# Recommender tower: look-up choices four steps later, left-over rows later, dense parts in three blocks

## The chip, the core and the metric

The kernel runs on one core of a Trainium2 chip (trn2). The metric is the device time of one execution in microseconds (us). The core has five engines, each with its own queue of instructions in a fixed order: TensorE (PE in the profile, its weight loads PEld), VectorE (DVE), ScalarE (ACT), GpSimd (POOL) and SyncE (SP), which here only issues DMAs. They wait for each other through semaphores.

## The reference, cut to what matters

Batch 2048, 39 id fields, embeddings of 16 numbers. A row of each field's table is taken by id, two layers of a compressed interaction network (CIN) are built on the 39 vectors, summed over the 16 dimensions, and three dense layers follow.

```python
e = jnp.stack([tbl_0[ids[:, 0]], ..., tbl_38[ids[:, 38]]], axis=1)      # [2048, 39, 16]
X0 = Xi = e
for W in [W0, W1]:                                                       # [39*39, 128], [39*128, 128]
    z = jnp.einsum('bmd,bnd->bdmn', X0, Xi)
    z = z.reshape(z.shape[0], z.shape[1], M0 * Xi.shape[1])
    Xi = jnp.einsum('bdp,po->bod', z, W)
    res.append(Xi)
z = jnp.sum(jnp.concatenate(res, axis=1), axis=-1)                       # [2048, 256]
h = jnp.concatenate([z, dense_ctx], axis=1)                              # [2048, 272]
h = jnp.maximum(h @ W_top1 + b_top1, 0.0)
h = jnp.maximum(h @ W_top2 + b_top2, 0.0)
y = h @ W_top3
```

21 of the tables have 1000 or 1250 rows, the others up to 125000. All data are float32.

## The kernel before

The batch is cut into 16 tiles of 128 samples, a tile into two blocks of 64 samples (block 2T is tile T's even one, 2T+1 its odd one), and a block into 12 steps: six pairs of slots, each for two halves of 32 samples. Blocks run one after another; beside the steps of a tile, its successor is prepared. Each engine's program walks the same blocks and steps, and the tables of constants in L94 to L107 say at which step of its own walk an engine does a side task. Since each queue is ordered, these constants are the schedule.

**Embeddings of a tile.** GpSimd gathers most fields from HBM with one indirect DMA each (L381), `emb` having room for four tiles. The first fields are looked up instead, in batches of 4 or 3 fields (LOOK_BATCHES): SP loads the ids broadcast over partitions (`load_wide`), ScalarE makes the distance of each id to a partition's range (`take_distance`, L398), VectorE a one-hot of it (`make_high`, L599), TensorE multiplies it with the tables (`look`, L705), and VectorE masks and sums the result (`choose`, L612 and L619). TILE_BATCHES gives the batches of each tile: 6 for tile 0, 5 for tile 1, 2 (eight fields) for the others. `batch_at` gives the place of a batch: `*_AT` entries under 12 are steps of the odd block before the tile's predecessor's even block, entries from 12 on steps of that even block. Tile 1's five batches are done in block 0, two steps apart.

**Turning.** In the odd block before the tile, ScalarE copies the rows at steps 0, 0, 1, 2 (`repeat_rows`, L415) and writes them to HBM (`write_rows`); TensorE transposes a quarter of the dimensions at each of steps 2 to 5 (`turn`, L690) into the one bank `turn_bank`; ScalarE copies each quarter out (`store_cols`, L438). `read_rows` reads the rows back in another layout (`x0t`), from which `fill_diagonal` (L460) makes `diag`. The bank is shared by look-ups, turns and the dense layers (`TOP_STEPS`).

**First CIN layer.** SP copies shifted rows of `cols` into three slots (`rotate`, L309, 10 DMAs a block) and the left-over rows into `left_in` (L317, 6 DMAs). VectorE multiplies two slots a step (`multiply`, L582) into one of four buffers `pairs` and the left-overs once a block (`multiply_left`, L590); TensorE multiplies with the weights (`cin1`, L720; `cin1_left`, L731). After steps 10 and 11 ScalarE copies the two halves out (`store_x1`).

**Second CIN layer.** `sum_moments` (L744) sums x1 against `diag` at two steps of the next block, `store_moments` (L451) copies it out, and `cin2` (L757) multiplies three fields a step, from step 9 of the tile's successor's even block on. `store_sums` and `store_cin2` put a tile's result in `res_sb`.

**Top.** For each 256 samples two hidden layers and the result run at steps 1 and 3 of even blocks: the first hidden layer where block % 4 is 2 (L773), the second and the result where it is 0 (L782, L789). The dense inputs are split into three bf16 parts in block 2 (`round_dense` on ScalarE, L504 and L506; `subtract_dense` on VectorE, L635), five pieces each.

VectorE's loop, in which a choice stands one step behind its look-up:

```python
multiply(block, step)
if step == LEFT_PRODUCT_AT:
    multiply_left(block)
if batch_at(block, step, 3):
    choose(*batch_at(block, step, 3), turn_bank[:, :])
if batch_at(block, step, 1):
    make_high(*batch_at(block, step, 1))
```

Of the kernel before, what the change touches and what calls it, by code (L numbers as in the profile page):

```python
# [86 lines left out]
TILE_BATCHES = [6, 5] + [2] * (TILES - 2)  # L87
# [3 lines left out]
DENSE_BLOCK, DENSE_AT = 2, 2  # L91
DENSE_SPLITS = [(at - which, which) for at in range(DENSE_PIECES + 1) for which in (1, 0) if 0 <= at - which < DENSE_PIECES]

DISTANCE_AT, HOT_AT, LOOK_AT, CHOOSE_AT = (9, 15), (11, 17), (16, 19), (17, 20)  # L94
FIRST_STEP = 2
MOMENTS_AT = (3, 7)
LEFT_AT = 7
LEFT_PRODUCT_AT = 4
MASKS_AT = 8
# [5 lines left out]
CIN2_AT = 9  # L105
CIN2_STEP = 3
RESULT_AT = 10  # L107
# [7 lines left out]
def batch_at(block, step, places):  # L115


    if block == 0:
        i, off = divmod(step - (0, 0, 1, 2)[places], FIRST_STEP)
        return (1, i) if off == 0 and 0 <= i < TILE_BATCHES[1] else None  # L120
# [18 lines left out]
def tower(nc, dense_w, dense_mask, ids, looked_ids, tables, looked_tables, more_tables, last_tables, turned_rows, pair_w, w1, w_top1a, b_top1, w_top2, b_top2, w_top3,  # L139
          ident_const, mask_const, high_const, low_const, out):  # L140
    ctx = ExitStack()
    with ctx:
# [85 lines left out]
        first_look_ps = [turn_bank[:, :], cin1_ps[0][:, :], cin1_ps[1][:, :], cin2_bank[:, :], *mom_banks[2:]]  # L228
        first_turn_ps = [bank.rearrange("p (d b) -> p d b", b=TILE) for bank in (cin1_ps[0][:, :], cin1_ps[1][:, :], *mom_banks[:2])]
# [69 lines left out]
        def _(sp):  # L299
# [87 lines left out]
        def _(act):  # L387
# [108 lines left out]
            def round_dense(i, which):  # L496

                at = dense_piece(i)
                act.wait_ge(dense_loaded, 32)
                if which:  # L500

                    act.wait_ge(dense_rest, DENSE_SPLITS.index((i, which - 1)) + 1)
                if which < 2:
                    nc.scalar.copy(dense_part[:, at], dense_raw[:, at]).then_inc(dense_rounded, 1)  # L504
                else:
                    nc.scalar.copy(dense_sb[:, at], dense_raw[:, at]).then_inc(dense_ready, 1)  # L506

            def run_block(block):
                tile, odd = tile_of(block), block % TILE_BLOCKS == 1
                following = turning(block)  # L510
                for step in range(STEPS):
                    if batch_at(block, step, 0):
                        take_distance(*batch_at(block, step, 0))
                    if following:
# [15 lines left out]
                    if not odd and block and 0 <= step - MASKS_AT < STRIP_SAMPLES:  # L530
                        fill_diagonal(tile, step - MASKS_AT)
                    if block == DENSE_BLOCK and step >= DENSE_AT:
                        for which in (2, 1, 0):
                            if 0 <= step - DENSE_AT - which < DENSE_PIECES:
                                round_dense(step - DENSE_AT - which, which)
                    if odd and step == RESULT_AT and tile:
                        store_sums(tile - 1)
                        store_cin2(tile - 1)
# [5 lines left out]
                if block == 0:  # L544
                    for i in range(STRIP_SAMPLES):
                        fill_diagonal(0, i)
# [4 lines left out]
            for quarter in range(QUARTERS):  # L551
                repeat_rows(0, quarter)
# [5 lines left out]
            for chunk in range(CHUNKS - HALVES, CHUNKS):  # L558
                store_moments(chunk)
            store_sums(TILES - 1)  # L560
# [7 lines left out]
        def _(dve):  # L568
# [61 lines left out]
            def subtract_dense(i, which):  # L630

                at = dense_piece(i)
                dve.wait_ge(dense_rounded, DENSE_SPLITS.index((i, which)) + 1)
# [32 lines left out]
            nc.vector.tensor_tensor(w0_sb[:, :, :], pair_raw[:, :, 0, :], pair_raw[:, :, 1, :], ALU.add).then_inc(w0_ready, 1)  # L666

            for block in range(BLOCKS):
                for step in range(STEPS):
# [7 lines left out]
                    if block == DENSE_BLOCK and step >= DENSE_AT:  # L677
                        for which in (1, 0):
                            if 0 <= step - DENSE_AT - which < DENSE_PIECES:
                                subtract_dense(step - DENSE_AT - which, which)  # L680

        @block.tensor
        def _(pe):
# [114 lines left out]
            for quarter in range(QUARTERS):  # L798
                turn(0, quarter, first_turn_ps[quarter])
# [11 lines left out]
            for block in range(BLOCKS):  # L811
                tile, following = tile_of(block), turning(block)
                for step in range(STEPS):
# [7 lines left out]
                    if batch_at(block, step, 2):  # L821
                        following_tile, i = batch_at(block, step, 2)

                        if i == 0 and block % 4 == 2:
                            at_least(pe, hid1_done, 4 * (block // 4))
                        elif i == 0:
                            at_least(pe, y_done, block // 4 - 1)
                        if i or block == 0:

                            pe.wait_ge(chosen_done, batches_before(following_tile) + i)  # L830
# [104 lines left out]
```

## Time and profile before

| | |
|---|---|
| time, median of 3 runs | 903.15 us (902.95 to 903.96) |
| profiled execution | 902.73 us, span 900.80 us |
| TensorE busy | 786.4 us, 87% of the span |
| VectorE, ScalarE busy | 364.2 us (40%), 303.3 us (34%) |
| GpSimd busy | 475.8 us (53%), all in the first 652 us |
| mean granted TensorE clock | 0.954 of full speed |
| DMA | 97.96 MB, mean 109 GB/s |

Busy time of an engine is the time of its instructions; matmuls overlap, and their ends are modelled. The granted clock is the share of TensorE's full clock that the chip allowed. The table of waits gives, for an engine's instructions of one line, how long the engine was idle before them and what released it. The timeline lists merged instructions with the idle time ahead of them.

### The profile page before, as it was taken

The numbers are of one execution on the slowest core, as the hardware profiler recorded it, in microseconds if no ns is written. First come the engines' busy times: TensorE is split into PE (matmuls) and PEld (weight loads), VectorE is DVE, ScalarE is ACT, GpSimd is POOL, SyncE is SP. The second block draws the span as 40 slices with busy tenths as digits, with TensorE's granted clock in tenths as the row PEclk, the third lists the DMA queues.
The fourth block names the chain that finished last, engine by engine and source line by source line (L and its number), as shares of the span: only waits on it lengthen the run. The fifth ranks groups of instructions, "written<-read, shape, count | busy, mean of one in ns | idle before, by whom it ended". The sixth has DMA issues, their size and how long they took to land.

```text
span 900.8 us, 18515 instructions
## 1 busy us (share of the span) xinstructions
PE 786.4 (87%) x7758; PEld 737.7 (82%) x7758; DVE 364.2 (40%) x555; ACT 303.3 (34%) x447; POOL 475.8 (53%) x477
## 2 busy tenths in 40 slices
PE   2456868989898999999898999989898999989988
PEld 2356768889797988889897989889797988979977
DVE  3346344352534334443534334352534334352410
ACT  1303334243332433243332434243242424332231
POOL 6777777777777777777777774747400000000000
PEclk9979878999999999999899989999899999999998
DMA  7882742656375564746375563746354362625200
GB/s 199 290 168 58 117 130 22 146 101 138 96 110 138 72 153 58 174 59 151 83 115 133 76 161 30 176 68 137 95 104 131 61 164 26 156 53 121 79 1 1
DMA packets 114456, 97.96 MB, mean 109 GB/s; under 512 B 81079, under 2 KB 89423, under 8 KB 114118
## 3 DMA queue, kind: packets, MB, share of 16 engines
q1 hardware_dynamic: 33190, 82.66, 32.4%
q10 hardware_dynamic: 66048, 10.23, 11.3%
q0 software_dynamic: 15136, 3.91, 6.3%
q8 instruction: 61, 1.00, 0.5%
q14 instruction: 21, 0.17, 0.1%
HBM read 26.60 MB, written 5.12 MB: 35 GB/s over the span
## 4 chain that ended last, share of the span: by engine, by line
PE 69%; ACT 9%; issue 6%; DVE 6%; DMA 4%; SPq 4%; ACTq 1%; DVEq 0%
PE cin_ps L720 31%; PE cin_bank L757 12%; PE mom_ps L744 8%; ACT rows L415 7%; PE cin_ps L731 4%; PE turn_bank L705 4%; DVE pairs L582 3%; PE turn_bank L773 3%; PE turn_bank L782 3%; PE turn_bank L690 3%; SPq L309 2%; DMA slots<-in_looked_ids 2%; DVE chosen L612 2%; ACT cols L438 1%; DMA left_in<-cols 1%
## 5 line engine op out<-in xcount | busy, mean ns | idle before, releaser
L381 POOL DMA_INDIRECT emb<-in_tbl,ids_sb x473 | 475.6, 1005 | 167.2 <-issue 143.2
L720 PE MATMUL cin_ps<-w_sb,pairs 128*128 128x128 f32 x3072 | 414.2, 284 | 78.3 <-DVE pairs L582 78.3
L720 PEld LDWEIGHTS cin_ps<-w_sb,pairs 128*128 128x128 f32 x3072 | 383.4, 198 | 92.2 <-DVE pairs L582 77.6
L582 DVE TENSOR_TENSOR pairs<-cols,slots 128x512 f32<-128x512 f32 x192 | 129.0, 690 | 150.6 <-PE cin_ps L720 101.5
L757 PE MATMUL cin_bank<-moments,w_sb 128*128 128x128 f32 x1248 | 177.7, 281 | 0.0
L582 DVE TENSOR_TENSOR pairs<-slots 128x512 f32<-128x512 f32 x192 | 129.7, 688 | 108.1 <-PE cin_ps L720 108.1
L757 PEld LDWEIGHTS cin_bank<-moments,w_sb 128*128 128x128 f32 x1248 | 158.3, 195 | 3.1
L451 ACT COPY moments<-mom_ps 128x1280 f32<-128x1280 f32 x64 | 78.4, 1226 | 243.7 <-PE mom_ps L744 243.7
L744 PE MATMUL mom_ps<-diag,x_sb 32*128 32x80 f32 x2048 | 77.1, 290 | 1.5 <-ACT moments L451 1.5
L445 ACT COPY x_sb<-cin_ps 128x512 f32<-128x512 f32 x64 | 37.5, 586 | 116.7 <-PE cin_ps L720 115.4
L744 PEld LDWEIGHTS mom_ps<-diag,x_sb 32*128 32x128 f32 x2048 | 67.1, 197 | 9.8 <-issue 3.0
L612 DVE TENSOR_TENSOR chosen<-turn_bank,low_hot 128x512 f32<-128x512 f32 x31 | 21.4, 689 | 99.9 <-PE turn_bank L705 95.7
L415 ACT COPY rows<-emb 128x468 f32<-128x468 f32 x64 | 59.4, 1010 | 0.0
L590 DVE TENSOR_TENSOR left<-left_in 128x512 f32<-128x512 f32 x32 | 22.1, 689 | 72.3 <-DMA left_in<-cols 72.3
L705 PE MATMUL turn_bank<-looked_sb,high_hot 125*128 125x128 f32 x248 | 40.7, 315 | 11.6 <-DMA looked_sb<-in_looked_tables 11.4
L438 ACT COPY cols<-turn_bank 128x512 f32<-128x512 f32 x60 | 35.1, 585 | 42.9 <-PE turn_bank L690 32.8
L705 PEld LDWEIGHTS turn_bank<-looked_sb,high_hot 125*128 125x128 f32 x248 | 35.6, 221 | 14.8 <-DMA looked_sb<-in_looked_tables 11.4
L690 PE MATMUL turn_bank<-ident_sb,rows 128*128 128x128 f32 x240 | 37.8, 281 | 6.0 <-ACT cols L438 3.0
L731 PE MATMUL cin_ps<-w_sb,left 56*128 56x128 f32 x512 | 40.9, 304 | 0.0
L619 DVE TENSOR_REDUCE emb<-chosen 128x64 f32<-128x512 f32 (+1 forms) x39 | 39.0, 999 | 1.3
L731 PEld LDWEIGHTS cin_ps<-w_sb,left 56*128 56x128 f32 x512 | 34.3, 204 | 2.9
L599 DVE TENSOR_SCALAR high_hot<-distance 128x512 f32<-128x512 bf16 (+1 forms) x39 | 17.2, 442 | 47.6 <-ACT distance L398 39.7
(78 smaller groups left out, 314.2 us busy)
## 6 DMA issues: line engine op xcount, KB each, us to landing
slots<-cols SPq DMA_DIRECT2D x224, 156.0 KB
slots<-cols SPq DMA_DIRECT2D x64, 200.0 KB
wide_ids<-in_looked_ids SPq DMA_DIRECT2D x32, 256.0 KB, 4.3
emb<-in_tbl,ids_sb POOLq DMA_INDIRECT x473
left_in<-cols SPq DMA_DIRECT2D x64, 112.0 KB
turned_rows<-rows ACTq DMA_DIRECT2D x16, 312.0 KB
left_in<-cols SPq DMA_DIRECT2D x64, 78.0 KB
x0t<-turned_rows ACTq DMA_DIRECT2D x16, 312.0 KB
```

What stands on the lines that cost most here:

```text
L381: pool.indirect_dma_start(out=emb[:, s % 2, t, f * DIM:(f + 1) * DIM], out_offset=None, in_=tables[f], in_offset=bass.IndirectOffsetOnAxis ...
L415: nc.scalar.copy(rows[:, dims, :ROWS].rearrange("p d (a m) -> p d a m", a=PARTS), by_dim[:, dims].unsqueeze(2).to_broadcast([P, TURN, PART ...
L438: nc.scalar.copy(dst, turned_ps.rearrange("p d b -> p b d")).then_inc(cols_done, 1)
L451: nc.scalar.copy(dst.rearrange("p m (j h b) -> p m j h b", j=SUBS, h=STRIPS), mom_ps[:, :, :SUBS * MOM].rearrange("p h (j b m) -> p m j h ...
L582: nc.vector.tensor_tensor(pairs[:, n % PAIR_BUFS, :], slot[x], slot[y], ALU.mult).then_inc(pairs_done, 1)
L612: nc.vector.tensor_tensor(chosen[:, :size].rearrange("p (f x d) -> p f x d", x=low, d=DIM), look[:, :size].rearrange("p (f x d) -> p f x d ...
L690: last = nc.tensor.transpose(turned_ps[:, i, :], rows[:, quarter * TURN + i, :], ident_sb[:, :])
L705: last = mm(look_to[:, f * size:(f + 1) * size], high_hot[:HIGH, f * TILE:(f + 1) * TILE], table[:, at:at + size], start=True, stop=True)
L720: last = mm(cin1_ps[half][:, j * OUT:(j + 1) * OUT], pairs[:, n % PAIR_BUFS, j * P:(j + 1) * P], w0_sb[:, group, :], start=(group == 0 and ...
L731: last = mm(cin1_ps[half][:, j * OUT:(j + 1) * OUT], left[at, j * P:(j + 1) * P], w0_sb[at, GROUPS, :], start=False, stop=False, skip_grou ...
L744: last = mm(mom_ps[:, h, j * MOM:(j + 1) * MOM], x1_sb[strip, chunk % HALVES, j * OUT:(j + 1) * OUT], diag[strip, chunk % TILE_CHUNKS * SU ...
L757: last = mm(cin2_ps, w1_sb[:, m, :], moments[:, tile % 2, m, :], start=(m == 0), stop=(m == FIELDS - 1))
```

## The change

TILE_BATCHES[1] goes from 5 to 2, so that tile 1 looks up eight fields and gathers 31 (before: looks up 18, gathers 21); its two batches run before block 0, between the transposes of tile 0. The steps of distances, one-hots, look-ups and choices change for all later tiles, so that VectorE's choice stands four steps after TensorE's look-up in their walks. Moment sums go to steps 4 and 9, left-over rows to steps 8 (product) and 9 (matmuls), `cin2` starts at step 11, `diag` is filled at step 3 of the odd block, results are stored at step 0 of the next even block. The dense parts are rounded and subtracted one part a time over blocks 0 to 2. SP loads the wide ids ahead of the rotation. TensorE gets a wait for a tile's first choice ahead of top steps at step 1 and waits for the turned columns ahead of the first look-up.

```diff
-TILE_BATCHES = [6, 5] + [2] * (TILES - 2)
+TILE_BATCHES = [6, 2] + [2] * (TILES - 2)
-DENSE_BLOCK, DENSE_AT = 2, 2
-DENSE_SPLITS = [(at - which, which) for at in range(DENSE_PIECES + 1) for which in (1, 0) if 0 <= at - which < DENSE_PIECES]
-
-DISTANCE_AT, HOT_AT, LOOK_AT, CHOOSE_AT = (9, 15), (11, 17), (16, 19), (17, 20)
-FIRST_STEP = 2
-MOMENTS_AT = (3, 7)
-LEFT_AT = 7
-LEFT_PRODUCT_AT = 4
-MASKS_AT = 8
+DENSE_ROUND_AT = (4, STEPS + 6, 2 * STEPS + 5)
+DENSE_REST_AT = (STEPS + 1, 2 * STEPS + 3)
+
+DISTANCE_AT, HOT_AT, LOOK_AT, CHOOSE_AT = (2, 8), (7, 12), (7, 17), (11, 21)
+MOMENTS_AT = (4, 9)
+LEFT_AT = 9
+LEFT_PRODUCT_AT = 8
+MASKS_AT = 3
-CIN2_AT = 9
+CIN2_AT = 11
-RESULT_AT = 10
+RESULT_AT = 0
...
+        second_look_ps = [turn_bank[:, :], cin2_bank[:, :], *mom_banks[2:], turn_bank[:, :]]
+        bank_free = (1, 4, 5, 6, 7)
...
-                rotate(block)
                 if block % TILE_BLOCKS == 1 and tile_of(block) + 2 < TILES:
                     for i in range(2):
                         load_wide(tile_of(block) + 2, i)
+                rotate(block)
...
+                    if odd and step == MASKS_AT:
+                        for i in range(STRIP_SAMPLES):
+                            fill_diagonal(tile, i)
...
-            for quarter in range(QUARTERS):
-                repeat_rows(0, quarter)
+            for i in range(QUARTERS):
+                if i < TILE_BATCHES[1]:
+                    take_distance(1, i)
+                repeat_rows(0, i)
...
+            make_high(1, 0)
             choose(0, TILE_BATCHES[0] - 1, first_look_ps[TILE_BATCHES[0] - 1])
...
+            for i in range(1, TILE_BATCHES[1]):
+                make_high(1, i)
+                choose(1, i - 1, second_look_ps[i - 1])
+            choose(1, TILE_BATCHES[1] - 1, second_look_ps[TILE_BATCHES[1] - 1])
...
-                    if block == DENSE_BLOCK and step >= DENSE_AT:
-                        for which in (1, 0):
-                            if 0 <= step - DENSE_AT - which < DENSE_PIECES:
-                                subtract_dense(step - DENSE_AT - which, which)
+                    for which, at in enumerate(DENSE_REST_AT):
+                        if 0 <= STEPS * block + step - at < DENSE_PIECES:
+                            subtract_dense(STEPS * block + step - at, which)
...
-            for quarter in range(QUARTERS):
-                turn(0, quarter, first_turn_ps[quarter])
+            for i in range(QUARTERS):
+                if i < TILE_BATCHES[1]:
+
+                    pe.wait_ge(chosen_done, bank_free[i])
+                    look(1, i, second_look_ps[i])
+                turn(0, i, first_turn_ps[i])
...
+                        if i == 0:
+                            pe.wait_ge(cols_done, QUARTERS * following_tile)
+                        elif block % 4 == 2:
                             at_least(pe, hid1_done, 4 * (block // 4))
...
+                        if which in (0, 2) and tile + 1 < TILES:
+
+                            pe.wait_ge(chosen_done, batches_before(tile + 1) + 1)
```

## Rows read from the trace of the kernel before

**Rows 1.** Waits: engine, line, releaser; us in total, times, longest.
```profile
PE cin_ps L720 <- DVE pairs L582: 78.3, 39, 8.2
```
**Rows 2.** Windows between row copies: length, busy PE PEld DVE ACT POOL, clock, DMA, GB/s.
```profile
85.59:148.05 62.46, 45.99 (x390) 43.44 (x391) 27.12 (x41) 24.59 (x37) 47.80 (x48) 0.78 0.45 91
148.05:194.74 46.69, 42.27 (x464) 40.24 (x464) 21.17 (x32) 16.66 (x24) 36.23 (x35) 1.00 0.58 119
...
295.56:345.04 49.48, 45.93 (x484) 43.30 (x483) 21.15 (x32) 18.34 (x29) 38.21 (x38) 1.00 0.57 113
...
395.02:447.63 52.61, 49.05 (x484) 46.15 (x484) 21.14 (x32) 18.33 (x29) 40.42 (x41) 0.94 0.52 107
447.63:497.34 49.71, 46.17 (x484) 43.40 (x484) 21.14 (x32) 17.78 (x27) 38.44 (x38) 1.00 0.57 113
...
804.23:900.80 96.57, 90.66 (x902) 84.23 (x901) 23.41 (x35) 28.01 (x45) 0.00 (x0) 0.96 0.22 50
```
**Rows 3.** Timeline, TensorE, 427 to 444: start, length, line, [idle before <- releaser].
```profile
427.67 1.16 PE L705 MATMUL turn_bank<-looked_sb,high_hot 125*128 125x128 f32 x8
...
431.59 2.70 PE L720 MATMUL cin_ps<-w_sb,pairs 128*128 128x128 f32 x16 [1.86 <-DVE pairs L582]
...
442.43 1.16 PE L720 MATMUL cin_ps<-w_sb,pairs 128*128 128x128 f32 x8 [1.53 <-DVE pairs L582]
```
**Rows 4.** Timeline, VectorE, at the first of these two stalls.
```profile
428.87 0.69 DVE L612 TENSOR_TENSOR chosen<-turn_bank,low_hot 128x512 f32<-128x512 f32 x1 [2.79 <-PE turn_bank L705]
...
430.85 1.29 DVE L582 TENSOR_TENSOR pairs<-cols,slots 128x512 f32<-128x512 f32 x2
```
**Rows 5.** Timeline, TensorE, odd step 0 of blocks 29 and 31.
```profile
803.83 1.06 PE L720 MATMUL cin_ps<-w_sb,pairs 128*128 128x128 f32 x8
...
847.29 1.06 PE L720 MATMUL cin_ps<-w_sb,pairs 128*128 128x128 f32 x8
```
**Rows 6.** Window just after the first stall, columns as in rows 2.
```profile
434.00:436.00 2.00, 2.00 (x34) 1.79 (x32) 0.00 (x0) 0.00 (x0) 1.39 (x3) 0.50 0.41 115
```
**Rows 7.** Timeline, TensorE, moment sums and left-overs in that stretch.
```profile
434.21 2.01 PE L744 MATMUL mom_ps<-diag,x_sb 32*128 32x80 f32 x32
436.16 2.08 PE L731 MATMUL cin_ps<-w_sb,left 56*128 56x128 f32 x16
```
**Rows 8.** Timeline, ScalarE and TensorE, a turn, and ScalarE's distance and fills.
```profile
447.63 3.75 ACT L415 COPY rows<-emb 128x468 f32<-128x468 f32 x4
...
452.67 0.66 PE L690 MATMUL turn_bank<-ident_sb,rows 128*128 128x128 f32 x4 [0.15 <-ACT cols L438]
...
464.93 0.72 ACT L398 ACTIVATE distance<-wide_ids,high_sb 128x512 bf16<-128x512 int32 x1
...
488.80 1.52 ACT L460 ACTIVATE diag<-x0t,mask_sb 128x624 f32<-128x624 f32 x2
```
**Rows 9.** Timeline, VectorE, the product of even step 2 (block 16).
```profile
419.01 1.29 DVE L582 TENSOR_TENSOR pairs<-cols,slots 128x512 f32<-128x512 f32 x2 [2.83 <-DMA slots<-cols]
```
**Rows 10.** SP's rotations (timeline), then two transfers of the chain: start, length.
```profile
40.56 9.39 SPq L309 DMA_DIRECT2D slots<-cols  x10
...
98.64 9.54 SPq L309 DMA_DIRECT2D slots<-cols  x10
...
54.71 7.28 DMA left_in<-cols
...
103.01 8.13 DMA slots<-cols
```
**Rows 11.** Window while the rows of tile 1 are written, columns as in rows 2.
```profile
90.00:96.00 6.00, 5.51 (x52) 5.15 (x53) 0.69 (x1) 2.49 (x4) 4.48 (x6) 0.62 0.94 60
```
**Rows 12.** GpSimd's gathers: ns min/median/max, first and last; idle between them, us and times.
```profile
L381 POOL DMA_INDIRECT emb<-in_tbl,ids_sb x473: 940/944/1477, 4.0 to 642.3; - x158
...
  issue: 143.2, 470
```
**Rows 13.** Timeline, VectorE, dense pieces in block 2.
```profile
118.57 1.41 DVE L635 SCALAR_TENSOR_TENSOR moments<-moments,dense_mask_sb 128x512 f32<-128x512 bf16 x2 [5.46 <-ACT moments L504]
```

More of the change, by code:

```diff
@@ L115, in batch_at @@
 def batch_at(block, step, places):
-    if block == 0:
-        i, off = divmod(step - (0, 0, 1, 2)[places], FIRST_STEP)
-        return (1, i) if off == 0 and 0 <= i < TILE_BATCHES[1] else None
     at = step + (STEPS if block % TILE_BLOCKS == 0 else 0)
@@ L500, in round_dense @@
                 if which:
-                    act.wait_ge(dense_rest, DENSE_SPLITS.index((i, which - 1)) + 1)
+                    act.wait_ge(dense_rest, DENSE_PIECES * (which - 1) + i + 1)
                 if which < 2:
@@ L529, in run_block @@
                         read_rows(0)
-                    if not odd and block and 0 <= step - MASKS_AT < STRIP_SAMPLES:
-                        fill_diagonal(tile, step - MASKS_AT)
-                    if block == DENSE_BLOCK and step >= DENSE_AT:
-                        for which in (2, 1, 0):
-                            if 0 <= step - DENSE_AT - which < DENSE_PIECES:
[L535 to L538, printed above, removed]
+                    for which, at in enumerate(DENSE_ROUND_AT):
+                        if 0 <= STEPS * block + step - at < DENSE_PIECES:
+                            round_dense(STEPS * block + step - at, which)
+                    if not odd and step == RESULT_AT and tile > 1:
+                        store_sums(tile - 2)
+                        store_cin2(tile - 2)
                     if top_step(block, step):
@@ L543, in run_block @@
                     store_x1(block, half)
-                if block == 0:
-                    for i in range(STRIP_SAMPLES):
-                        fill_diagonal(0, i)
             act.wait_ge(look_loaded, 32)
@@ L559, in _ @@
                 store_moments(chunk)
+                if chunk == CHUNKS - HALVES:
+                    store_sums(TILES - 2)
+                    store_cin2(TILES - 2)
             store_sums(TILES - 1)
@@ L632, in subtract_dense @@
                 at = dense_piece(i)
-                dve.wait_ge(dense_rounded, DENSE_SPLITS.index((i, which)) + 1)
+                dve.wait_ge(dense_rounded, DENSE_PIECES * which + i + 1)
                 side = 1 if i == DENSE_PIECES - 1 else 0
@@ L676, in _ @@
                         make_high(*batch_at(block, step, 1))
-                    if block == DENSE_BLOCK and step >= DENSE_AT:
-                        for which in (1, 0):
-                            if 0 <= step - DENSE_AT - which < DENSE_PIECES:
-                                subtract_dense(step - DENSE_AT - which, which)
+                    for which, at in enumerate(DENSE_REST_AT):
+                        if 0 <= STEPS * block + step - at < DENSE_PIECES:
+                            subtract_dense(STEPS * block + step - at, which)
         @block.tensor
@@ L822, in _ @@
                         following_tile, i = batch_at(block, step, 2)
-                        if i == 0 and block % 4 == 2:
+                        if i == 0:
+                            pe.wait_ge(cols_done, QUARTERS * following_tile)
+                        elif block % 4 == 2:
                             at_least(pe, hid1_done, 4 * (block // 4))
-                        elif i == 0:
+                        else:
                             at_least(pe, y_done, block // 4 - 1)
-                        if i or block == 0:
-                            pe.wait_ge(chosen_done, batches_before(following_tile) + i)
+                        pe.wait_ge(chosen_done, batches_before(following_tile) + i)
                         look(following_tile, i, turn_bank[:, :])
```

## Prediction

> **What bounds the kernel now.** I read the table of waits first [rows 1]. TensorE waits for VectorE's products 39 times, 78.3 us in all; no other wait of TensorE comes near. The kernel's pace is TensorE's, and what it loses it loses behind VectorE. Next I cut the span into stretches at the moments when ScalarE starts the row copies of a tile (L415), since these mark one tile each [rows 2]. Three parts appear: a start up to 148.05 us (the copies for tile 2), thirteen tiles of 46.7 to 52.6 us up to 804.23, and a last part of 96.57 us. In the tiles TensorE is busy all but about 3.5 us; in 85.59 to 148.05 it is busy 46 of 62.5 us, at a granted clock of 0.78. So the start is poor, the tiles lose about 7%.
>
> Where a tile loses it is seen in TensorE's timeline [rows 3]: two idle times before L720, 1.86 us and 1.53 us, both released by VectorE's `pairs`. VectorE's timeline [rows 4] says why: it starts `chosen` (L612) at 428.87, as soon as the look-up of 427.67 has ended, and begins its next product only at 430.85. Its queue is ordered, products run at most four steps ahead (PAIR_BUFS), and CHOOSE_AT puts a choice one step behind its look-up. VectorE has thus given up its lead when TensorE asks for the next product. The last tile is the control: block 30 has no look-ups, and from odd step 0 at 803.83 to odd step 0 at 847.29 there are 43.46 us [rows 5]. Two look-ups of 1.1 us [rows 3] make it 45.6, against 49.48 for the same kind of tile (first hidden layer, full clock) [rows 2]. A tile's two stalls are worth 3.9 us by this, 3.4 by the idle times alone. I take 3.8, as restarts cost a little too.
>
> Every second tile from 395 on takes 52.6 us, not 49.5 [rows 2]. There the granted clock is 0.50, the lower level of 1.2 GHz, in 434 to 436 [rows 6], and moment sums and left-overs take 2.01 and 2.08 us [rows 7], twice their time at full clock. It comes just after the 1.86 us stall, and the extra 3.1 us go with it. The last tile, with the same hidden layer but no stall, is at its fast time. The Trainium skill ("TensorE: Matmul & The Clock Gate", Part 1) says that activity releases the throttle, so that here four tiles' 3.1 us would come back; the last tile agrees.
>
> **The change, part by part.**
>
> *Choices four steps behind.* Look-ups after odd step 7 and even step 5, choices in VectorE's queue after the products of odd step 11 and even step 9. When VectorE waits for a look-up, products for four more steps are made. A choice holds VectorE 2.0 us [rows 4]; four steps of TensorE last over 3.5 us (8 matmuls each, 1.06 us with the overlap into what follows, some 0.9 without [rows 5]), and odd steps carry `cin2` too. Both stalls go: -3.8 us in each of 13 tiles, and -3.1 in four of them for the clock. Queued behind a choice on VectorE are the next product, and `make_high` of the second batch; both have cover. The new waits of TensorE on `chosen_done` before top steps 1 are for a choice that ended a block earlier. `cin2` (from even step 11) only shifts; so do `store_sums` and `store_cin2`, which ScalarE now does at even step 0, one step before the hidden layer asks.
>
> *ScalarE's odd block.* The distance of batch 0 now stands at odd step 2, ahead of the last of the four row copies. The copies are 3.75 us for four, and the second turn (L690) already waits 0.15 us for the chain that runs through them [rows 8]. A distance is 0.72 us long, some 0.62 in a queue [rows 8]. It is not hidden: +0.62 us per tile. What could exclude it is that TensorE is late there for another reason; I see none. The two `diag` fills (1.52 us [rows 8]) come to odd step 3, between two column copies. After the second column copy TensorE has a step, a `cin2` part, a turn and another step, 26 matmuls of some 0.11 us, 2.9 us, before the moment sum needs `diag`: hidden, with about 0.6 us to spare. If that cover is gone they cost up to 1.5 us a tile. Bounds of the whole: 0 to 2.1 us a tile; I take 0.62.
>
> *Left-overs later.* Product at step 8, TensorE's part at step 9. In steady tiles the transfers are no bound: VectorE waited 2.83 us for the slots at 419.01 [rows 9] behind which TensorE had work, and two `cin2` parts and a look-up now stand before them. SP's `load_wide` moves ahead of the odd rotation: two issues, about 0.9 us later for that rotation, which is issued a block ahead. No cost.
>
> *The start.* (a) Tile 1 loses three batches; its two others run before block 0. Between the turns of tile 0, TensorE waits for `make_high(1,1)`, for which VectorE must first finish `w0`; with a distance between the row copies and a look-up at half clock (2.3 us, twice 1.1) the columns of tile 0, and so SP's rotation (40.56 [rows 10]), come about 2.6 us later (bounds 1 to 4): 43.2. (b) Block 0's left-overs landed at 54.71 + 7.28 = 62.0 [rows 10]; SP's order is kept, so 64.6. `write_rows(0)` and `read_rows(0)` are now issued beside these transfers. Such a write kept the DMA engines at 0.94 for 6 us while moving only 60 GB/s [rows 11]; the read was behind them before. I add 1 to 5 us, say 2.5: 67. By then products up to step 8 are made. Step 9, left-overs and steps 10, 11 are 4 us at full clock, 8 at half; with the x1 copies the row copies of tile 1 start at 74 (71 to 78), against 85.59. (c) They also need tile 1's gathers, now 18 + 31 = 49. GpSimd starts at 4.0 and takes 0.94 + 0.30 us each [rows 12]: the last is issued by 65.5. No row shows when a gather lands; bounds 0 to the 8 us of a slot transfer [rows 10], so up to 73.5: just hidden. By the Trainium skill ("DMA: Bandwidth & Descriptors", Anatomy of one DMA) a gather has some 2 us fixed, an estimate of 67.5 to 68, which changes nothing in the sum. (d) From row copies to SP's rotation of block 2 was 98.64 - 85.59 = 13 us [rows 10]: 87. Its second slot landed at 111.14, 12.5 later [rows 10]: 99.5, which lets TensorE go on. (e) From 111.14 it took 37 us to the copies of tile 2, because ScalarE and VectorE passed the dense pieces to and fro in one block, with ScalarE held at a moment sum in between: VectorE waited 5.46 us for a rounding [rows 13]. In three blocks each side's pieces are done long before the other asks. What is left are ten steps, two moment sums, left-overs and a look-up: 9 to 10.6 us [rows 5] and 4 x 1.1 [rows 3, 7], with copies 15 to 16, or 20 at mixed clocks: 116 (110 to 124). Gathers of tile 2 are the 80th: 4.0 + 80 x 1.25 = 104, or 108 with the slower pace under load; hidden. So tile 2's copies start at 116, not 148.05: -32.
>
> *The end.* Nothing but order changes, and the last `cin2` work ends together with step 11: 96.57 stays.
>
> **Sum.** 116 + 43.5 (the tile without top steps, 46.69 - 3.8 + 0.62) + 6 x 46.3 (49.48 - 3.8 + 0.62) + 6 x 46.5 (49.71 likewise) + 96.6 = 812.9 us. The profiled execution before has 902.73 us for a span of 900.80, 1.93 around it: 814.8, predicted 815. It stands 0.4 us under the median of the runs, 903.15.
>
> **Rivals.**
> A. *The clock still falls* in the tiles with the first hidden layer. For it: it fell in four of six; against it: the last tile. 4 to 6 times 3.1 us: 827 to 834.
> B. *The start gives half.* The row transfers and tile 0's slots share the engines, or the clock stays at half through blocks 0 to 2. For it: 0.94 at 60 GB/s [rows 11], clock 0.78 [rows 2]. 815 + 16 = 831. The Trainium skill ("DMA: Bandwidth & Descriptors", Queues, rings and completion order) has each DMA engine take turns between queues, packet by packet, which speaks for this; [rows 11] agrees that small packets fill it.
> C. *The turn becomes the stall.* Distance and `diag` fills stand on ScalarE between column copies, and the moment sum waits for them: 1.5 us in 14 tiles, 836. For it: the turn already waits [rows 8]; against it: 0.6 us of slack.
> D. *Gathers bound the tiles; slower.* Tile 1 puts ten more ahead. A tile needs 31 in 46.4 us. From 1.50 us each they decide, and at 1.71 (53 us a tile) the kernel is slower than before. The longest single one was 1.48 + 0.30 [rows 12]; the median is 1.25. Over 905.
> E. The stalls move and nothing is gained: 903; then [rows 5] would have to be a special case.
>
> **How the numbers follow.** Forecast 0.58; A 0.12; B 0.13; C 0.12; D 0.03; E 0.02. The low end takes the best of the start (110), a hidden distance (-8) and 3.9 for the stalls: near 803. The high end takes in B and C: 837. A measurement tells 0.2%, 1.8 us, from no change. Forecast, A, B and C are all faster: 0.95; 0.02 the same, 0.03 slower.
>
> **What would show it.** TensorE's wait for `pairs` falls from 78 us to under 20, nearly all in the start; tiles of 46 to 47 us, none with a clock of 0.94; the second turn waits about 0.8 us for `cols`; copies of tile 2 near 116; last part 96 to 97. I am wrong if tiles are over 48 us (C), if every second one is 3 us longer (A), if tile 2's copies come after 125 (B), or if row copies wait for GpSimd's gathers (D).

## Result and profile after

| | before | after |
|---|---|---|
| time, median of four (lowest to highest) | 903.29 us (902.95 to 903.96) | 806.67 us (806.40 to 809.65) |
| profiled execution, span | 902.73, 900.80 us | 806.71, 804.90 us |
| TensorE waits for `pairs` | 78.3 us, 39 times | 15.8 us, 4 times |
| mean granted clock | 0.954 | 0.985 |

The ratio of the times is 0.8937 (95% interval 0.8915 to 0.8959): 96.6 us faster. The forecast was 815 us, between 803 and 837.

The windows between the row copies of the tiles (columns as in [rows 2]; the copies are L413 in this kernel):

```profile
36.63:74.78 38.15, 23.12 (x145) 21.55 (x144) 15.68 (x24) 9.18 (x17) 29.18 (x29) 0.78 0.77 155
74.78:113.21 38.43, 34.50 (x387) 32.78 (x386) 24.74 (x39) 21.25 (x33) 29.47 (x30) 0.96 0.62 125
113.21:155.11 41.90, 41.13 (x464) 39.89 (x464) 22.77 (x34) 16.61 (x25) 32.31 (x31) 1.00 0.68 148
155.11:200.85 45.74, 45.02 (x484) 43.00 (x484) 21.61 (x32) 18.25 (x29) 35.37 (x34) 1.00 0.57 126
200.85:247.30 46.45, 45.72 (x484) 43.25 (x484) 21.60 (x32) 17.77 (x27) 35.98 (x35) 1.00 0.57 121
...
708.28:804.90 96.62, 90.69 (x914) 84.36 (x913) 23.87 (x35) 29.21 (x47) 0.00 (x0) 0.98 0.22 50
```

Tiles now last 45.74 us (first hidden layer) and 46.45 (second), six of each, all at full clock; the one without top steps lasts 41.90. The copies of tile 2 start at 113.21 us, not 148.05. The last part is what it was: 96.62 against 96.57. (In the runs below that edit the changed kernel it lasts 96.9 to 98.1 us at a clock of 0.98 to 0.96, though none of them edits it, so a difference of 1.5 us in a time can come from there.)

TensorE's waits in two whole tiles, 385 to 477 us, come from the table of waits. Only the second turn waits in each:

```profile
PE turn_bank L695 <- ACT cols L436: 1.5, 2, 0.7
```

Why the product stalls of [rows 3] are gone is seen in VectorE's timeline at the second look-up of a tile, which answers to [rows 4], with TensorE's beside it:

```profile
422.00 1.06 PE L710 MATMUL turn_bank<-looked_sb,high_hot 125*128 125x128 f32 x8
422.89 3.74 PE L725 MATMUL cin_ps<-w_sb,pairs 128*128 128x128 f32 x32
```
```profile
423.09 0.69 DVE L612 TENSOR_TENSOR chosen<-turn_bank,low_hot 128x512 f32<-128x512 f32 x1 [0.20 <-PE turn_bank L710]
423.82 1.04 DVE L619 TENSOR_REDUCE emb<-chosen 128x64 f32<-128x512 f32 x1
424.78 1.28 DVE L582 TENSOR_TENSOR pairs<-slots 128x512 f32<-128x512 f32 x2
```

While VectorE chooses, TensorE runs 32 matmuls, four steps whose products were made before. VectorE waits 0.20 us for the look-up, where it waited 2.79.

The start, in the order of the prediction: SP's rotation of block 0, the first product, the left-overs, the copies of tile 1, SP's rotation of block 2 and its second slot, as timeline rows of three engines:

```profile
42.59 10.43 SPq L307 DMA_DIRECT2D slots<-cols  x10
...
87.49 10.10 SPq L307 DMA_DIRECT2D slots<-cols  x10
```
```profile
52.05 1.31 DVE L582 TENSOR_TENSOR pairs<-cols,slots 128x512 f32<-128x512 f32 x2 [10.87 <-DMA slots<-cols]
...
65.49 0.69 DVE L590 TENSOR_TENSOR left<-left_in 128x512 f32<-128x512 f32 x1 [3.53 <-DMA left_in<-cols]
```
```profile
74.37 0.50 ACT L407 COPY rows<-emb 128x176 f32<-128x176 f32 x1
```
```profile
97.77 1.29 DVE L582 TENSOR_TENSOR pairs<-cols,slots 128x512 f32<-128x512 f32 x2 [1.48 <-DMA slots<-cols]
```

Against 43.2, 67, 74, 87 and 99.5 in the prediction these are 42.6, 65.5, 74.4, 87.5 and 97.8.

### The profile page after: what moved, and what is told of

Read it like the earlier page. It is cut to its first block, busy times and chain, and to the rows that moved or that the text cites. A ratio compares the mean times of both kernels' runs of the same rounds, so it can differ in the third digit from the quotient of the medians.

```text
span 804.9 us, 18492 instructions
## 1 busy us (share of the span) xinstructions
PE 748.4 (93%) x7738; PEld 708.4 (88%) x7738; DVE 364.3 (45%) x546; ACT 300.3 (37%) x444; POOL 499.9 (62%) x487
## 4 chain that ended last, share of the span: by engine, by line
PE 79%; ACT 9%; DMA 4%; SPq 3%; issue 2%; ACTq 1%; DVE 1%; DVEq 0%
PE cin_ps L725 37%; PE cin_bank L762 14%; PE mom_ps L749 8%; ACT rows L413 6%; PE cin_ps L736 4%; PE turn_bank L778 3%; PE turn_bank L787 3%; PE turn_bank L710 3%; PE turn_bank L695 3%; DMA slots<-in_looked_ids 2%; SPq L307 2%; DMA slots<-cols 1%; ACT cols L436 1%; ACT distance L396 1%; PE turn_bank L794 1%
## 5 line engine op out<-in xcount | busy, mean ns | idle before, releaser
L379 POOL DMA_INDIRECT emb<-in_tbl,ids_sb x483 | 499.7, 1035 | 150.4 <-issue 146.9
L725 PE MATMUL cin_ps<-w_sb,pairs 128*128 128x128 f32 x3072 | 396.8, 278 | 15.8 <-DVE pairs L582 15.8
L725 PEld LDWEIGHTS cin_ps<-w_sb,pairs 128*128 128x128 f32 x3072 | 369.6, 194 | 25.3 <-issue 12.0
L749 PE MATMUL mom_ps<-diag,x_sb 32*128 32x80 f32 x2048 | 72.5, 278 | 1.5 <-ACT moments L449 1.5
L749 PEld LDWEIGHTS mom_ps<-diag,x_sb 32*128 32x128 f32 x2048 | 62.9, 186 | 9.2 <-issue 1.6
L413 ACT COPY rows<-emb 128x468 f32<-128x468 f32 x64 | 60.7, 1002 | 0.0
L695 PE MATMUL turn_bank<-ident_sb,rows 128*128 128x128 f32 x240 | 37.5, 279 | 12.7 <-ACT cols L436 12.4
L710 PE MATMUL turn_bank<-looked_sb,high_hot 125*128 125x128 f32 x240 | 33.7, 286 | 11.8 <-DMA looked_sb<-in_looked_tables 11.1
L436 ACT COPY cols<-turn_bank 128x512 f32<-128x512 f32 x60 | 35.2, 586 | 21.6 <-PE turn_bank L695 11.8
L695 PEld LDWEIGHTS turn_bank<-ident_sb,rows 128*128 128x128 f32 x240 | 27.8, 143 | 15.8 <-ACT cols L436 15.3
L710 PEld LDWEIGHTS turn_bank<-looked_sb,high_hot 125*128 125x128 f32 x240 | 30.8, 201 | 12.1 <-DMA looked_sb<-in_looked_tables 11.1
L476 ACT ACTIVATE hid_sb<-turn_bank,bias_sb 128x256 f32<-128x256 f32 x29 | 12.2, 471 | 46.8 <-PE turn_bank L779 44.5
L778 PE MATMUL turn_bank<-res_sb,top1a_sb 128*128 128x256 f32 x112 | 28.1, 380 | 0.0
```

Of the source, the lines that this page charges most:

```text
L379: pool.indirect_dma_start(out=emb[:, s % 2, t, f * DIM:(f + 1) * DIM], out_offset=None, in_=tables[f], in_offset=bass.IndirectOffsetOnAxis ...
L413: nc.scalar.copy(rows[:, dims, :ROWS].rearrange("p d (a m) -> p d a m", a=PARTS), by_dim[:, dims].unsqueeze(2).to_broadcast([P, TURN, PART ...
L436: nc.scalar.copy(dst, turned_ps.rearrange("p d b -> p b d")).then_inc(cols_done, 1)
L695: last = nc.tensor.transpose(turned_ps[:, i, :], rows[:, quarter * TURN + i, :], ident_sb[:, :])
L710: last = mm(look_to[:, f * size:(f + 1) * size], high_hot[:HIGH, f * TILE:(f + 1) * TILE], table[:, at:at + size], start=True, stop=True)
L725: last = mm(cin1_ps[half][:, j * OUT:(j + 1) * OUT], pairs[:, n % PAIR_BUFS, j * P:(j + 1) * P], w0_sb[:, group, :], start=(group == 0 and ...
```

## Experiments

Each kernel differs from one of the two by the edit that its row names. "Tile 2" is the start of that tile's row copies, and the last column the length of the tiles between two such starts, both from the one execution whose trace was kept. The times are medians of four executions or more, except for choices 1 and 2 steps behind, choices as before, dense in block 2 and tile 1 with 4 batches, which ran once each.

| run | edit on | us | tile 2, us | tiles, 1st / 2nd hidden layer, us |
|---|---|---|---|---|
| before | | 903.29 | 148.05 | 49.5 to 52.6 / 49.7 to 50.0 |
| after | | 806.67 | 113.21 | 45.74 / 46.45 |
| choices 1 step behind | after | 841.98 | 118.17 | 48.05 / 48.8 |
| choices 2 steps behind | after | 825.33 | 115.36 | 46.97 / 47.69 |
| choices as before | after | 873.74 | 119.47 | 49.0 to 50.9 / 49.8 to 51.4 |
| choices as changed | before | 836.16 | 138.52 | 45.87 / 46.38 |
| distance at step 3 | after | 799.84 | 113.57 | 45.15 / 45.84 |
| dense in block 2 | after | 814.46 | 119.77 | 45.75 / 46.46 |
| dense in three blocks | before | 896.33 | 135.31 | 49.7 to 52.6 / 49.7 to 51.6 |
| left-overs early | after | 824.99 | 124.24 | 46.15 / 46.86 |
| tile 1: 4 batches | after | 807.49 | 112.78 | 45.75 / 46.45 |
| tile 1: 2 batches | before | 894.28 | 136.28 | 49.5 / 49.7 to 52.9 |
| 8 more gathers | after | 816.03 | 120.50 | 45.75 / 46.45 |
| rows written later | after | 806.86 | 115.66 | 45.74 / 46.45 |

### How far behind a choice must stand

```diff
-DISTANCE_AT, HOT_AT, LOOK_AT, CHOOSE_AT = (2, 8), (7, 12), (7, 17), (11, 21)
+DISTANCE_AT, HOT_AT, LOOK_AT, CHOOSE_AT = (2, 8), (7, 12), (7, 17), (8, 18)
```

> The changed kernel with CHOOSE_AT (8, 18): choices one step behind the look-ups, as before, all else as changed. Theory (VectorE spends its lead on a choice that waits for the look-up): after even step 6 TensorE has 0.9 us of work and VectorE needs 2.7 us (choice 1.7, product 0.7, waits 0.3), a stall of 1.8 us; in odd blocks the cin2 parts cover 2.2 us of it, a stall of 0.5 us. With restarts 2.4 us in 14 tiles: 840 us; up to 855 us if the granted clock falls in tiles again. Rival (the stalls came from the left-over product or from slots, which have moved): within 5 us of 806.7.

841.98 us. TensorE's timeline around one even look-up, and the next odd one:

```profile
347.87 3.00 PE L725 MATMUL cin_ps<-w_sb,pairs 128*128 128x128 f32 x24 [1.53 <-DVE pairs L582]
...
374.82 1.16 PE L725 MATMUL cin_ps<-w_sb,pairs 128*128 128x128 f32 x8 [0.21 <-DVE pairs L582]
```

The stalls are back at the places foretold, 2.3 us a tile with what restarting costs. The longest of them in a tile is 1.53 us, and the granted clock stayed at 1.00 in these tiles. For two steps:

```diff
+DISTANCE_AT, HOT_AT, LOOK_AT, CHOOSE_AT = (2, 8), (7, 12), (7, 17), (9, 19)
```

> The changed kernel with CHOOSE_AT (9, 19): choices two steps behind. Theory: even block 2.7 us against two steps of 1.8 us, a stall of 0.9 us; odd block none; 14 tiles: 820 us. Rival (any step between them is enough, or only the place relative to the left-over product counts): 806.7 us.

825.33 us. The tiles are 1.24 us longer, with an idle time of 0.66 us in each. The second step of lead is worth 1.1 us a tile, the third and the fourth together 1.24; whether three steps would do was not tried. It is the place of the choice that sets the stall.

### The choices alone, from both sides

In the changed kernel, with the two waits ahead of look-ups and top steps put back to those of before:

```diff
-DISTANCE_AT, HOT_AT, LOOK_AT, CHOOSE_AT = (2, 8), (7, 12), (7, 17), (11, 21)
+DISTANCE_AT, HOT_AT, LOOK_AT, CHOOSE_AT = (9, 15), (11, 17), (16, 19), (17, 20)
...
-                        if which in (0, 2) and tile + 1 < TILES:
-
-                            pe.wait_ge(chosen_done, batches_before(tile + 1) + 1)
```

> The changed kernel with distances, one-hots, look-ups and choices at the places of before (look-ups after even steps 4 and 7, choices one step behind, no distance at odd step 2). Theory: tiles of 49.0 to 49.7 us, which is 3.2 us more in 13 tiles, 848 to 852 us, and up to 865 us if the granted clock falls in every second tile, as before, when two stalls of over 1.5 us stand within 11 us. It shows whether two such stalls are enough for the clock to fall; with one stall of 1.53 us and one of 0.2 it did not.

873.74 us, over both expectations. Two stalls of 1.86 and 1.53 us stand in TensorE's timeline. The windows of two tiles show the granted clock at 0.97 in each, not at 0.94 in every second, and one of 3 us just behind the first stall shows where it fell:

```profile
356.04 3.58 PE L725 MATMUL cin_ps<-w_sb,pairs 128*128 128x128 f32 x16 [1.86 <-DVE pairs L582]
...
363.03 1.16 PE L725 MATMUL cin_ps<-w_sb,pairs 128*128 128x128 f32 x8 [1.53 <-DVE pairs L582]
```
```profile
266.97:317.87 50.90, 47.18 (x484) 44.79 (x483) 21.45 (x32) 18.34 (x29) 38.91 (x40) 0.97 0.55 110
317.87:369.24 51.37, 47.87 (x484) 45.03 (x483) 21.12 (x32) 17.84 (x28) 39.29 (x40) 0.97 0.56 110
...
356.50:359.50 3.00, 3.00 (x16) 3.00 (x16) 1.29 (x3) 0.00 (x0) 2.39 (x3) 0.50 0.64 182
```

From 360 us on, and so behind the second stall too, the clock is full again. The last two tiles, where it stayed full, are 49.04 and 49.78 us long, 3.3 us over those of the changed kernel. But the edit also takes the distance away from odd step 2, which gives back 0.6 us a tile (see the experiment on the distance below), so the stalls cost 3.9 us in each tile, and the clock 1.6 to 1.7 in ten of them. The same edit the other way round, in the kernel before (with the waits that go with it):

```diff
-DISTANCE_AT, HOT_AT, LOOK_AT, CHOOSE_AT = (9, 15), (11, 17), (16, 19), (17, 20)
+DISTANCE_AT, HOT_AT, LOOK_AT, CHOOSE_AT = (2, 8), (7, 12), (7, 17), (11, 21)
```

> The kernel before with only the steps of distances, one-hots, look-ups and choices of tiles 2 to 15 as changed, and the waits that go with them. Theory (the steady part of the gain is the choices' alone, the clock's share with it): 3.2 us less in each of 13 tiles and 3.1 more in four of them, tiles of 45.7 and 46.5 us, 848 us (840 to 855, with something in the start). Rival (the left-overs, moment sums or cin2 had to move too): tiles above 47 us, over 865 us.

836.16 us, ratio to before 0.9253 (0.9182 to 0.9324), faster than expected. Two of its tiles:

```profile
320.43:366.81 46.38, 45.64 (x484) 43.25 (x484) 21.37 (x32) 17.76 (x27) 36.02 (x35) 1.00 0.59 120
366.81:412.68 45.87, 45.13 (x484) 43.08 (x484) 21.37 (x32) 18.36 (x29) 35.50 (x35) 1.00 0.60 122
```

These are within 0.2 us the changed kernel's tiles: the steady part of the gain needs nothing but the new places of distances, one-hots, look-ups and choices. Of the 68.4 us between the spans, 59 are in the tiles and 9.5 in the start (138.52 against 148.05). The choices are worth 67 us whether taken out (873.74 - 806.67, one execution) or put in (903.29 - 836.16).

### The distance ahead of the last row copy

```diff
-DISTANCE_AT, HOT_AT, LOOK_AT, CHOOSE_AT = (2, 8), (7, 12), (7, 17), (11, 21)
+DISTANCE_AT, HOT_AT, LOOK_AT, CHOOSE_AT = (3, 8), (7, 12), (7, 17), (11, 21)
```

> The changed kernel with DISTANCE_AT (3, 8): the distance of batch 0 behind the first column copy, where ScalarE is idle some 0.7 us, not ahead of the last row copy. Theory (that distance is not hidden): 0.62 us less in 14 tiles, 798 us, and the second turn waits 0.15 us again. Rival 1 (TensorE is late there for another reason): 806.7 us. Rival 2 (it now delays the second column copy and the diag fills, and the moment sum waits): 812 us or more.

799.84 us (798.46 to 800.96), ratio to before 0.8836 (0.8789 to 0.8883). Every tile is 0.6 us shorter. ScalarE's timeline shows the distance in the gap between two column copies, the fills behind the second:

```profile
386.30 0.59 ACT L436 COPY cols<-turn_bank 128x512 f32<-128x512 f32 x1 [0.65 <-ACT rows L413]
386.78 0.72 ACT L396 ACTIVATE distance<-wide_ids,high_sb 128x512 bf16<-128x512 int32 x1
...
387.63 0.59 ACT L436 COPY cols<-turn_bank 128x512 f32<-128x512 f32 x1
388.11 1.52 ACT L458 ACTIVATE diag<-x0t,mask_sb 128x624 f32<-128x624 f32 x2
```

The second turn no longer waits. The term of 0.62 us stands, and this kernel beats both.

### The start, part by part

*Dense parts.* In the changed kernel DENSE_ROUND_AT and DENSE_REST_AT replaced by the loops of before, all in block 2:

```diff
+                    if block == DENSE_BLOCK and step >= DENSE_AT:
+                        for which in (1, 0):
+                            if 0 <= step - DENSE_AT - which < DENSE_PIECES:
+                                subtract_dense(step - DENSE_AT - which, which)
```

> The changed kernel with the dense parts all in block 2, passed to and fro as before. Theory (their exchange between ScalarE and VectorE stops the products): row copies of tile 2 12 to 20 us later, 819 to 827 us. Rival (block 2 was slow before for its look-ups, its late slots and the half clock, which are gone): 5 us or less, under 812 us.

814.46 us, between the two. Tile 1's copies start 2 us sooner, those of tile 2 6.6 later: 8.5 us in block 2. From the waits in that stretch:

```profile
PE cin_ps L727 <- DVE pairs L583: 5.8, 3, 4.5
DVE moments L636 <- ACT moments L502: 4.7, 1, 4.7
```

VectorE waits 4.7 us for a rounding, as in [rows 13], and TensorE 4.5 behind it. The last part is 1.2 us longer and makes up the rest of the 7.8 us. The mirror of this edit, in the kernel before:

> The kernel before with the dense parts alone in three blocks. The prediction laid the 37 us from block 2's second slot to the row copies of tile 2 on the exchange of the dense parts (some 20 of them). The reverse edit in the changed kernel cost 8.5 us in that stretch and gave 1.9 back ahead of it. Theory now (most of the start's gain is not the dense parts'): 5 to 9 us faster than before, row copies of tile 2 at 139 to 143. Rival (the prediction's): 15 to 21 us faster, 127 to 133.

896.33 us, ratio 0.9917 (0.988 to 0.9953). Tile 2's copies start at 135.31, 12.7 us sooner, between the two expectations; but the time fell by only 7. The rest went back in the tiles: two of its windows, one with the clock at 0.97 and one at full:

```profile
288.54:339.65 51.11, 47.51 (x484) 44.78 (x484) 21.24 (x32) 18.34 (x28) 39.23 (x40) 0.97 0.55 110
492.17:541.84 49.67, 45.92 (x484) 43.30 (x484) 21.34 (x32) 18.34 (x29) 38.09 (x39) 1.00 0.57 113
```

*Left-overs.*

```diff
-LEFT_AT = 9
-LEFT_PRODUCT_AT = 8
+LEFT_AT = 7
+LEFT_PRODUCT_AT = 4
```

> The changed kernel with the left-over product at step 4 and its matmuls after step 7, as before. Theory (left-overs are late in block 0 alone): VectorE stands at step 4 of block 0 until they land at 65.5 us with seven steps still to make, 4 to 6 us more, and nothing in the steady tiles: 811 to 813 us. Rival (they are late in every tile, as VectorE waited for them before): 1 us or more a tile, over 820 us. Rival (no use of it at all): 806.7 us.

824.99 us (ratio to before 0.916, 0.9113 to 0.9207): 18 us slower than the changed kernel, far more than expected. Tile 1's copies come 4.8 us later, as foretold, but tile 2's 11.0. From TensorE's timeline, the stall in block 0 and the three in block 2:

```profile
68.18 5.49 PE L725 MATMUL cin_ps<-w_sb,pairs 128*128 128x128 f32 x24 [6.44 <-DVE pairs L582]
...
100.42 2.02 PE L725 MATMUL cin_ps<-w_sb,pairs 128*128 128x128 f32 x16 [1.05 <-ACT x_sb L443]
102.95 3.03 PE L725 MATMUL cin_ps<-w_sb,pairs 128*128 128x128 f32 x24 [0.51 <-DVE pairs L582]
111.48 2.08 PE L725 MATMUL cin_ps<-w_sb,pairs 128*128 128x128 f32 x8 [4.45 <-DVE pairs L582]
```

VectorE stands at its step 4 until left-overs land, in block 2 as in block 0 (12.8 us together). Steady tiles are 0.4 us longer without any wait of TensorE's; here the left-overs' matmuls no longer follow the moment sum's, and a group of eight behind matmuls of another shape shows 1.16 us in the rows, not 1.06. That this is the reason was not tried by itself.

*Tile 1's batches.*

> The changed kernel with TILE_BATCHES [6, 4]: tile 1 looks up 15 fields ahead of block 0 and gathers 24. Theory (tile 1's gathers are hidden, its look-ups ahead of block 0 are not): two more look-ups between the turns, columns of tile 0 and all behind them 4 to 6 us later, 811 to 813 us. Rival (the 31 gathers of tile 1 hold its row copies): these start sooner, 800 to 805 us.

807.49 us in its one execution, with `TILE_BATCHES = [6, 4]`: no difference. The left-overs were used at 67.28 us, 1.8 later, as two more look-ups cost; but the copies of tile 1 came 1.0 us sooner. The windows of the same microseconds, this kernel first, then the changed one:

```profile
66.00:69.00 3.00, 0.96 (x9) 0.77 (x8) 1.72 (x3) 0.00 (x0) 2.18 (x3) 1.00 0.83 193
69.00:72.00 3.00, 3.00 (x34) 2.76 (x33) 0.82 (x2) 0.00 (x0) 2.29 (x3) 1.00 0.81 164
```
```profile
66.00:69.00 3.00, 2.16 (x10) 1.94 (x10) 1.99 (x4) 0.00 (x0) 2.32 (x2) 0.51 0.79 201
69.00:72.00 3.00, 3.00 (x21) 2.78 (x22) 1.80 (x3) 0.00 (x0) 2.25 (x2) 0.50 0.55 162
```

In 69 to 72 TensorE did 34 matmuls in the one at full clock and 21 in the other at half. Ahead of it stood, again in this order:

```profile
55.91 10.68 PE L725 MATMUL cin_ps<-w_sb,pairs 128*128 128x128 f32 x72 [11.92 <-DVE pairs L582]
68.63 1.16 PE L725 MATMUL cin_ps<-w_sb,pairs 128*128 128x128 f32 x8 [2.04 <-DVE pairs L582]
```
```profile
52.91 6.98 PE L725 MATMUL cin_ps<-w_sb,pairs 128*128 128x128 f32 x48 [10.96 <-DVE pairs L582]
60.81 2.94 PE L725 MATMUL cin_ps<-w_sb,pairs 128*128 128x128 f32 x24 [0.92 <-DVE pairs L582]
66.84 2.08 PE L725 MATMUL cin_ps<-w_sb,pairs 128*128 128x128 f32 x8 [3.08 <-DVE pairs L582]
```

The clock gave back what the look-ups took, so the run doesn't tell whether gathers hold the copies. In the kernel before, `TILE_BATCHES = [6, 2]` alone:

> The kernel before with TILE_BATCHES [6, 2] alone: tile 1's last three batches out of block 0, ten more gathers. Theory (in block 0 each batch stops the products until its choice is made): row copies of tile 1 at 75 to 78 and not 85.6, all behind them 8 to 10 us earlier, 893 to 895 us. Rival (gathers of tile 1, landed at about 70, and the left-overs hold block 0 anyway): 900 us or more.

894.28 us, ratio 0.9899 (0.9795 to 1.0004), as expected but not clear of no change. Tile 2's copies start at 136.28, 11.8 us sooner. Then the clock falls in six tiles: in the first, without top steps (52.58 us against 46.69), and in five with the second hidden layer (52.8 against 49.7). In the kernel before it fell in tiles with the first.

*Gathers.* Eight gathers into a spare tile ahead of tile 1's:

```diff
+                if tile == 1:
+                    for f in range(8):
+                        pool.indirect_dma_start(
+                            out=spare[:, f, :], out_offset=None, in_=tables[LOOKED + f],
...
```

> The changed kernel with eight more gathers of 16 columns, into a spare tile, ahead of tile 1's: GpSimd is 10 us later from there on. Theory (the last gather of tile 1 is issued at 65.5 us and lands within some us, row copies at 74.4; tile 2's are issued by 104, row copies at 112.8): 2 to 4 us of the 10 reach the time, 809 to 811 us. Rival (gathers bind already): 10 us, 817 us. Rival (far from binding): 806.7 us.

816.03 us, 9.4 more, near the rival. ScalarE's copies now wait for a gather, twice:

```profile
ACT rows L414 <- DMA emb<-in_tbl,ids_sb: 7.2, 2, 4.7
```

GpSimd is 10 us later, and the copies of tile 1 come 5.1 us later. That is no proof of 5 us of cover in the changed kernel. Its last gather for tile 1 is issued at 64.97 us, and the copies at 74.37 wait for none, so its trace doesn't say when that gather landed. Three runs above leave these gathers as they are, and in them ScalarE was ready sooner and had to wait: 2.15 us until 73.15 with choices 1 step behind, 2.52 until 73.60 with 2 steps, 1.78 until 72.43 with the dense parts in block 2. The last gather of tile 1 and the copy that waited for it, in the first of them:

```profile
66.01 0.94 POOL L379 DMA_INDIRECT emb<-in_tbl,ids_sb  x1 [0.30 <-issue]
```
```profile
73.15 0.50 ACT L407 COPY rows<-emb 128x176 f32<-128x176 f32 x1 [2.15 <-DMA emb<-in_tbl,ids_sb]
```

That is 7.1 us from issue to landing, while the DMA engines were busy to 0.76 to 0.81 (64 to 72 us). With eight more gathers it was 3.8 us (75.62 to 79.46), with the DMA engines at 0.13 to 0.28 (72 to 80 us), so that part of the 10 us was made good. The cover in the changed kernel is then an estimated 1 to 2 us, 74.37 against 72.4 to 73.6. Tile 2's copies are 7.3 us later; another 1.5 us are in the last part (98.1 us against 96.6, clock 0.90 and not 0.95 in its last 33 us).

*The row write beside the first slots.*

```diff
                     if block == 0 and step == FIRST_WRITE_AT:
+                        act.wait_ge(pairs_used, 5)
                         write_rows(0)
```

> The changed kernel with the write of tile 0's rows (and all that stands behind it on ScalarE) held until TensorE has used five products, so that it does not run beside the first slot transfers. Theory (small packets take the DMA engines from the slots, but the sum of the transfers ahead of the left-overs stays): first product at 48 to 49 us, not 52, left-overs at 65 as before: 805 to 807 us. Rival (the contention at the first slots costs the start what it delays them by): 3 to 4 us faster, 803 us.

806.86 us: no difference in the time. The trace is of an execution of 810.35 us, the longest of the four. The first product starts at 49.41, not 52.05, and the left-overs at 63.64, not 65.49:

```profile
49.41 1.36 DVE L583 TENSOR_TENSOR pairs<-cols,slots 128x512 f32<-128x512 f32 x2 [7.73 <-DMA slots<-cols]
```
```profile
63.64 0.69 DVE L591 TENSOR_TENSOR left<-left_in 128x512 f32<-128x512 f32 x1 [5.83 <-DMA left_in<-cols]
```

The small packets do hold the slots back, by 2.6 us, and the left-overs by 1.9. What that is worth the run doesn't tell. ScalarE had copied x1 out at 72.3 us, not 74.5, but then it waited for the gathers of tile 1:

```profile
75.55 0.49 ACT L407 COPY rows<-emb 128x176 f32<-128x176 f32 x1 [3.23 <-DMA emb<-in_tbl,ids_sb]
```

So the copies came 1.2 us later than in the changed kernel. The edit had also moved the read of tile 0's rows, which stands behind the write in ScalarE's queue, from 50.71 to 67.49 us, beside the last gathers.

## Why the prediction was right, and where not

*The stalls.* Right in cause, place and nearly in size. Taking back the distance's 0.6 us, a tile with the first hidden layer gained 4.3 us (49.48 - 45.74 + 0.6) and one with the second 3.9 (49.71 - 46.45 + 0.6), against 3.8. The tile without top steps gained 1.6 us more than was said. With the new places of the choices alone, on the kernel before, it lasts 43.80 us and not 41.90, so other parts of the change shortened it too; which ones was not tried. The tiles make 5 of the 8 us by which the sum (812.9) lay over the span (804.9).

*The clock.* All tiles run at full clock, so 3.1 us came back in four tiles, as the step says. It overlooked a fifth, also with the first hidden layer, that paid 1.6 us in the kernel before, so that the clock fell in five of six such tiles and not in four:

```profile
194.74:245.86 51.12, 47.56 (x484) 44.87 (x484) 21.26 (x32) 18.36 (x29) 39.24 (x40) 0.97 0.54 110
```

The step tied the fall to the 1.86 us stall. The traces bear this out, but not the tie to the first hidden layer. In the tiles of the kernel before and of the three runs that keep both stalls (choices as before; dense in three blocks and two batches, on the kernel before) the clock fell 30 times. Each fall began at the end of an idle time of 1.86 us or more, or within 1.5 us behind it, and it was over before the stall of some 1.5 us in the same tile. None began behind a stall of some 1.5 us, and with choices 1 step behind, where no tile has a longer one, there was none. A stall of 1.86 us did not always bring it: in the kernel before seven of twelve passed at full clock. Which tiles pay moves with the start, and why is not shown. Rival A did not come.

*ScalarE's distance.* Right: 0.62 us predicted, 0.60 by the run that moves it; the second turn waited 0.73 us after 0.15. The `diag` fills cost nothing, so rival C did not come.

*The start.* Its sum was near, 116 against 113.21, its shares were not, so that the sum came out is in part luck. Step (e) laid the 37 us of block 2 mainly on the dense parts. Undone alone they cost 8.5 us there; the left-overs, priced at nothing outside block 0, cost 6.3 there and 4.8 in block 0; the choices (one step behind) 5 up to tile 2's copies. Any one of them lets VectorE's queue stand. In the kernel before, dense parts, tile 1's batches and choices gave 12.7, 11.8 and 9.5 us alone, 34 of the 34.8 us without the left-overs, which weren't tried there. Undone in the changed kernel, dense parts, left-overs and choices cost 6.6, 11.0 and 5.0 us, and two batches more nothing. So what a part is worth depends on the others. The moves of `load_wide`, moment sums, `diag` and `cin2` were not tried by themselves. Steps (a) to (d) came out within 2 us each. Of the 2.5 us for the row write 1.9 were there at the left-overs; whether they are on the path stays open. Rival B did not come.

*Gathers.* Called just hidden, and so they are, by some 1 to 2 us for tile 1: in three runs with the same gathers, and in the one with the rows written later, the copies of tile 1 waited 1.8 to 3.2 us for them, until 72.4 to 75.6 us. The estimate of 67.5 to 68 in step (c) was too early. Rival D, gathers that bound the tiles, stayed out.

*The end.* As said.

*The range.* The terms named for its low end (110 for the start, 8 us for the distance, 0.1 us a tile for the stalls) give 799.7 us and not 803. The measured time lies inside either.

## What to carry to other kernels

In an ordered queue that runs a few steps ahead of its consumer, work that waits for the consumer belongs several steps behind what it waits for. With four buffers, four steps behind cost nothing here, two 1.24 us a tile and one 2.3. Look for every such operation of the leading engine, transfers it waits for included: three different ones stood in the same block, and any one of them stopped the products. When a kernel stalls, judge an edit by the granted clock of each stretch too, since the kernel with stalls can lose elsewhere what it gains at the start. And look at what the next engine waits for when the first wait has gone: the gathers, hidden in the changed kernel, held ScalarE in four runs in which it was ready 2 to 4 us sooner.

## What the runs showed of the hardware that was not expected

The kernel before did not repeat as well in later groups of runs: all but two of its 27 executions there lay between 896.1 and 910.4 us (mean clock 0.960 at 896.1, and 0.945 and 0.957 at two of 909.0). The two other kernels with both stalls a tile that ran four times or more spread likewise, 892.4 to 902.4 us and 890.9 to 903.9. The changed kernel spread from 806.4 to 809.7, and the five kernels without such stalls that ran four times by 1.2 to 4.2 us each. So the unsteady time goes with the stall of 1.86 us a tile, behind which the clock falls in some tiles and not in others.

The same microseconds ahead of the left-overs show that a later start can end sooner. With four batches for tile 1 TensorE had run 10.7 us on end, idled 2.0 and was at full clock behind it. In the changed kernel it had run 7.0 us, idled 0.9, run 2.9, idled 3.1 and was at half for over 4 us.

A gather took 7 us from issue to landing while the DMA engines were busy to 0.8 with the slots, and 3.8 us when they were nearly free. That their load is the reason fits, but was not tried by itself.
